# Up weights split by ScalarE, sigma first on GpSimd, loads on two queues, filler products respread

## The edit

The raw up weights are loaded once. ScalarE copies them into the float32r tile piece by piece, at fixed places of its program, and GpSimd's converting loads of the up weights are gone. GpSimd computes sigma before it subtracts anything. The parameters `pa` come by ScalarE's queue, and the weight loads on the sync queue no longer wait for the context. GpSimd's sixth subtraction and the loads of the down weights' high parts wait for the first weighted pair instead of the routing weights. The transposes of the routing weights stand behind pair 6, and the filler products are 12, 2, 1, 3, 3 instead of 8, 6, 1, 0, 0.

```diff
--- before.py
+++ after.py
@@ -107,14 +107,15 @@
 
 AHEAD = 14
 UP_AFTER = {1: 14, 2: 15, 3: 16}
-ROUTED_WEIGHTS = 9
+ROUTED_WEIGHTS = 6
 SHARED_WEIGHTS = 2
 SQ_EARLY = 5
 SQ_LEAD = 6
 HI_LEAD = 4
 G_LEAD = 2
-WARM = [8, 6, 1, 0, 0]
+WARM = [12, 2, 1, 3, 3]
 UP_LO_EARLY = 4
+UP_HI_AFTER = {1: 5, 2: 6, 3: 7}
 LO_LAG = 3
 NG_T = 5
 OWN = 10
@@ -281,7 +282,7 @@
                                                           ("ident", "zero", "half", "cmat", "cblk", "blk"))
         s_ctxv, s_kcb = sem("s_ctxv"), sem("s_kcb")
 
-        l_uphi = [sem(f"l_uphi{c}") for c in range(len(UP_CHUNKS))]
+        s_uphi = [sem(f"s_uphi{p}") for p in range(len(UP_PIECES))]
         s_uplo = [sem(f"s_uplo{p}") for p in range(len(UP_PIECES))]
         s_dnlo = [sem(f"s_dnlo{p}") for p in range(len(DN_PIECES))]
         l_dnhi = [sem(f"l_dnhi{c}") for c in range(len(DN_CHUNKS))]
@@ -321,7 +322,7 @@
 
             for c in within(UP_PIECES[p], UP_CHUNKS):
                 eng.wait_ge(l_up[c], 16)
-                eng.wait_ge(l_uphi[c], 16)
+            eng.wait_ge(s_uphi[p], 1)
             eng.tensor_tensor(up_lo[:, UP_PIECES[p], :], up_raw[:, UP_PIECES[p], :],
                               up_hi[:, UP_PIECES[p], :].bitcast(F32), ALU.subtract).then_inc(s_uplo[p], 1)
 
@@ -341,10 +342,9 @@
 
         @block.sync
         def _(sp):
-            for dst, src, s in ((pa_s, pa, l_pa), (x_s, x_tok, l_x), (xT, xT_in, l_xT), (mask_u8, mask, l_mask)):
+            for dst, src, s in ((x_s, x_tok, l_x), (xT, xT_in, l_xT), (mask_u8, mask, l_mask)):
                 sp.dma_start(dst[:], src).then_inc(s, 16)
 
-            sp.wait_ge(l_ctx, 16)
             for c, units in enumerate(UP_CHUNKS):
                 sp.dma_start(up_raw[:, units, :], up[:, units, :]).then_inc(l_up[c], 16)
             for c, units in enumerate(DN_CHUNKS):
@@ -378,29 +378,17 @@
             pool.wait_ge(s_ve, 1)
             pool.tensor_tensor(rstd1[:], ve[:], neg_half[:], ALU.pow).then_inc(s_rstd1, 1)
 
-            def up_high(c):
-
-                pool.dma_start(up_hi[:, UP_CHUNKS[c], :], up[:, UP_CHUNKS[c], :]).then_inc(l_uphi[c], 16)
-
-            pool.wait_ge(l_ctx, 16)
-            up_high(0)
-            up_high(1)
-            up_low(pool, 0)
-            up_high(2)
-            up_high(3)
-
             pool.wait_ge(s_var, 1)
             pool.tensor_tensor(sigma[:], var_s[:], pos_half[:], ALU.pow).then_inc(s_sigma, 1)
 
             pool.wait_ge(s_rz, 1)
-            up_high(4)
-            for p in range(1, UP_LO_EARLY):
+            for p in range(UP_LO_EARLY):
                 up_low(pool, p)
 
             pool.wait_ge(s_v2, 1)
             pool.tensor_tensor(rstd2[:], v2[:], neg_half[:], ALU.pow).then_inc(s_rstd2, 1)
 
-            pool.wait_ge(s_comb, NT)
+            pool.wait_ge(s_g[0], PAIR)
             up_low(pool, UP_LO_EARLY + 1)
             for c, units in enumerate(DN_CHUNKS):
                 pool.dma_start(dn_hi[:, split(units), :], dn[:, units, :]).then_inc(l_dnhi[c], 16)
@@ -423,10 +411,16 @@
 
         @block.scalar
         def _(act):
-            for dst, src, s in ((ctxT, ctxT_in, l_ctx), (pb_s, pb, l_pb)):
+            for dst, src, s in ((pa_s, pa, l_pa), (ctxT, ctxT_in, l_ctx), (pb_s, pb, l_pb)):
                 act.dma_start(dst[:], src).then_inc(s, 16)
             act.preload_act_table_set("exp_and_others")
 
+
+            def up_high(p):
+
+                for c in within(UP_PIECES[p], UP_CHUNKS):
+                    act.wait_ge(l_up[c], 16)
+                act.copy(up_hi[:, UP_PIECES[p], :], up_raw[:, UP_PIECES[p], :]).then_inc(s_uphi[p], 1)
 
             act.wait_ge(l_ctx, 16)
             act.copy(ctxT_v[:].rearrange("p i b (t k) -> p i b t k", t=2),
@@ -439,6 +433,7 @@
 
             act.wait_ge(s_qTp, 1)
             act.copy(qT[:], qT_ps).then_inc(s_qT, 1)
+            up_high(0)
             act.wait_ge(s_mTp, 1)
             act.wait_ge(s_tg, 1)
             act.activation(mT[:, 0:H], mT_ps[:, 0:H], ACT.Copy, scale=tg[:, 0:1]).then_inc(s_mT, 1)
@@ -452,6 +447,8 @@
                 act.copy(vw[:, 2 * i:2 * i + 2, :], vw_ps[i]).then_inc(s_vw, 1)
 
             values(0)
+            up_high(1)
+            up_high(2)
 
             for t in range(NT):
                 if t == 2:
@@ -465,6 +462,7 @@
                 act.wait_ge(s_pTp, i + 1)
                 act.copy(pT[0:SEQ, i, 0, :], pT_ps[i][0:SEQ]).then_inc(s_pT0, 1)
 
+            up_high(3)
             act.wait_ge(s_bias, 1)
             for i in range(2):
                 act.wait_ge(s_x2c, i + 1)
@@ -474,6 +472,7 @@
                 act.activation(x_sq[:, HALF[i]], x2h_ps[i], ACT.Square, bias=bias_c[:]).then_inc(s_xsq, 1)
 
             act.preload_act_table_set("sigmoid_and_others")
+            up_high(4)
 
             def relu(j):
                 act.wait_ge(s_h, j + 1)
@@ -496,6 +495,8 @@
             done = 0
             for j in range(1, AHEAD):
                 relu(j)
+                if j in UP_HI_AFTER:
+                    up_high(UP_HI_AFTER[j])
                 if j == SHARED_WEIGHTS + 1:
 
                     act.wait_ge(s_wshp, 1)
```

## The program it belongs to

```python
scores = (q @ k.T) / sqrt(128)
scores = (scores - mean(scores)) / (std(scores, ddof=1) + 1e-8)       # per query
attn = softmax(scores + where(mask, -1e-32, 0))
x = x + tanh(g_xattn) * (tile(attn @ v, 16) @ Wout + bout)            # q from layernorm(x), k and v from ctx
xf = layernorm(x)
combine = top-8 sigmoid weights of 64 experts, within the best 4 of 8 groups, scaled
routed = sum over e of combine[:, e] * (relu(xf @ up[e])**2 @ down[e])   # up 128 x 64, down 64 x 128
shared = relu(xf @ shared_up)**2 @ shared_down                        # 128 x 256, 256 x 128
out = x + tanh(g_ffn) * (routed + shared)
```

## Baseline

| | us |
|---|---|
| median of 3 runs | 97.15 |
| lowest and highest run | 96.3, 97.24 |
| span of the profiled execution, slowest of 8 cores | 95.8 |
| spans of the 8 cores | 92.9 to 95.8 |
| busy TensorE, VectorE, ScalarE, GpSimd | 82.1, 57.4, 42.6, 33.3 |
| matmuls of line 740 (`keep_warm`), 15 records | 6.3 |

### Profiler output for the unedited kernel

The page is one execution under the profiler, slowest core; times in us unless marked ns, Lnnn a source line. Parts: engine busy times, 40 slices in busy tenths (PEclk is TensorE's granted clock), DMA queues, the critical chain, the costliest instruction groups (busy, mean ns, idle before and its releaser), DMA issues.

```text
span 95.8 us, 1059 instructions; the slowest of 8 cores (92.9 to 95.8 us)
## 1 busy us (share of the span) xinstructions
PE 82.1 (86%) x323; PEld 58.4 (61%) x323; DVE 57.4 (60%) x135; ACT 42.6 (44%) x61; POOL 33.3 (35%) x51
## 2 busy tenths in 40 slices
PE   6997868950789999999999999999999777777990
PEld 2335647720467997988888885665587444444860
DVE  5206422003722518896990990767889999999651
ACT  3310032200639005746999988957799800000000
POOL 6002600086664400002999508595222222220000
PEclk9999555579555555599999999999999999999999
DMA  0889999999993000000298004164956555664003
GB/s 15 160 258 272 271 303 287 302 370 323 295 261 114 0 0 3 0 0 0 29 330 298 7 3 176 43 219 157 322 181 219 219 219 221 243 241 171 0 0 110
DMA packets 5477, 15.91 MB, mean 166 GB/s; under 512 B 864, under 2 KB 1376, under 8 KB 5472
## 3 DMA queue, kind: packets, MB, share of 16 engines
q0 software_dynamic: 2880, 10.09, 31.7%
q1 hardware_dynamic: 2304, 5.29, 18.4%
q10 hardware_dynamic: 288, 0.46, 1.8%
HBM read 9.29 MB, written 0.26 MB: 100 GB/s over the span
## 4 chain that ended last, share of the span: by engine, by line
PE 50%; DMA 16%; DVE 16%; issue 7%; POOL 5%; ACT 3%; SPq 0%; DVEq 0%; POOLq 0%; ACTq 0%
PE banks L848 10%; DMA up_hi<-in_up 10%; PE banks L854 9%; PE banks L849 9%; DVE g_lo L630 8%; DMA x_s<-in_x_tok 6%; PE banks L880 5%; PE banks L822 4%; DVE own L623 3%; PE banks L871 2%; PE banks L892 2%; PE banks L900 2%; POOL up_lo L325 1%; PE banks L811 1%; POOL up_hi L383 1%
## 5 line engine op out<-in xcount | busy, mean ns | idle before, releaser
L325 POOL TENSOR_TENSOR up_lo<-up_raw,up_hi 128x512 fp32r<-128x512 f32 (+1 forms) x7 | 9.9, 1434 | 21.9 <-DVE vw L709 11.8
L848 PE MATMUL banks<-x_hi,up_hi 128*128 128x512 f32 x34 | 16.4, 482 | 0.6 <-ACT x_hi L471 0.6
L623 DVE TENSOR_TENSOR own<-own,banks 128x1024 f32<-128x1024 f32 x11 | 13.1, 1214 | 5.0 <-ACT own L491 5.0
L487 ACT ACTIVATE own<-banks 128x1024 f32<-128x1024 f32 x13 | 13.1, 1037 | 6.2 <-PE banks L854 6.1
L849 PE MATMUL banks<-x_hi,up_lo 128*128 128x512 f32 x34 | 14.3, 422 | 0.0
L854 PE MATMUL banks<-x_lo,up_hi 128*128 128x512 f32 x34 | 14.3, 427 | 0.0
L491 ACT ACTIVATE own<-own 128x1024 f32<-128x1024 f32 x13 | 13.5, 1062 | 0.0
L892 PE MATMUL banks<-g_lo,dn_hi 128*128 128x512 f32 x24 | 8.3, 426 | 3.6 <-DVE g_lo L630 3.6
L630 DVE TENSOR_TENSOR g_lo<-own,g_hi 128x1024 fp32r<-128x1024 f32 x8 | 9.9, 1250 | 0.0
L888 PE MATMUL banks<-g_hi,dn_hi 128*128 128x512 f32 x24 | 9.9, 412 | 0.0
L889 PE MATMUL banks<-g_hi,dn_lo 128*128 128x512 f32 x24 | 9.5, 397 | 0.0
(11 more groups left out here) (152 smaller groups left out, 122.0 us busy)
## 6 DMA issues: line engine op xcount, KB each, us to landing
g_hi<-own POOLq DMA_DIRECT2D x8, 512.0 KB, 2.9
dn_raw<-in_dn SPq DMA_DIRECT2D x4, 512.0 KB, 14.4
g_hi<-up_raw POOLq DMA_DIRECT2D x4, 512.0 KB, 2.9
dn_hi<-in_dn POOLq DMA_DIRECT2D x3, 512.0 KB, 5.1
up_raw<-in_up SPq DMA_DIRECT2D x2, 512.0 KB, 7.9
up_hi<-in_up POOLq DMA_DIRECT2D x2, 512.0 KB, 6.8
up_raw<-in_up SPq DMA_DIRECT2D x1, 640.0 KB, 10.0
up_hi<-in_up POOLq DMA_DIRECT2D x1, 640.0 KB, 6.8
```

What stands on the lines that cost most here:

```text
L325: eng.tensor_tensor(up_lo[:, UP_PIECES[p], :], up_raw[:, UP_PIECES[p], :], up_hi[:, UP_PIECES[p], :].bitcast(F32), ALU.subtract).then_inc( ...
L487: act.activation(act_t[j], h_ps[SLOT_OF[j]], ACT.Relu).then_inc(s_relu, 1)
L623: dve.tensor_tensor(act_t[j], act_t[j], weight.unsqueeze(1).to_broadcast([P, PAIR, NTOK]), ALU.mult).then_inc(s_g[j], PAIR)
L848: pe.matmul(h, up_hi[:, i, :], x_hi[:], start=True, stop=False)
```

## Expected

The prediction took a chain, not an engine, as the bound: late sigma delays the exponentials and x_hi. From 97.15 us it took 3.4 us for the earlier x_hi and 1.3 us for the clock: 92.4 us, between 89.8 and 95.0.

## On the chip

Run time went down by 5.1%.

The changed kernel took 94.16 us (median of 5 runs, 91.82 to 94.28), the kernel before 97.15 us (median of 5, 96.3 to 97.58). The ratio is 0.9487, with an interval of 0.9396 to 0.9578. The ratio leaves out the runs in which the cores of one die lagged behind at a lower clock, so it belongs to the runs of 91.82 and 92.32 us and not to the median; the two medians differ by 3.0 us, 3.1%.

| | before | after |
|---|---|---|
| span of the slowest core, us | 95.8 | 89.4 |
| spans of the 8 cores, us | 92.9 to 95.8 | 85.4 to 89.4 |
| mean span of the 8 cores, us | 94.26 | 87.56 |
| granted clock, by core | 0.855 to 0.890 | 0.904 to 0.960 |
| busy ScalarE, GpSimd on the slowest core, us | 42.6, 33.3 | 46.7, 30.0 |

A forecast was written before the change was run, and what follows sets the result against it.

The forecast's parts named there:

- The bound: a chain through the wait for sigma, ahead of x_hi, and an unchanged tail: Around the change: a chain binds, not an engine; sigma, taken up at 21.90 us, delays the exponentials, on which x_hi hangs.
- Sigma at about 15 us: On GpSimd: with 2.2 MB of converting loads out of the front, sigma can be there at about 15 us.
- The exponentials held next by ScalarE's copy of vw and two casts behind it, 1.2 us: On ScalarE: two casts behind the copy, an estimated 1.2 us together, start the exponentials at about 19.8 us, 3.9 us earlier.
- Six fillers in the score chain give back 0.5 us: In the score chain: six filler products, partly in idle time, give back an estimated 0.5 us.
- 3.4 us by x_hi: From sigma to x_hi: net gain of 3.4 us, all on the path, since what follows hangs on x_hi.
- The clock behind x_hi, 1.3 us, limited by ScalarE at 20.5 us from the scores to the end of relu 13: Up products: full clock lets them run ahead until ScalarE limits them; worth up to 2.7 us, one half counted, 1.3 us.
- The fillers hold the clock: On TensorE, at half speed from 24 to 41 us: the shorter wait and the fillers may hold its clock at full.
- The routing weights behind pair 6 save little: On VectorE: earlier routed weights save little, as it would only wait longer for square 5; no size given.

## Looking back

### Why the prediction came out right, with one term far off

The main cause of the gain is that sigma no longer waits for a load. Before, GpSimd reached it at 21.3 us (mean of the cores), 8.4 us after its input was there, because it stood in program order behind a subtraction that needed a converting load of weights. On the slowest core of the kernel before, sigma starts at 21.90 behind these two rows, the subtraction and the issue of further loads:

```profile
19.58 1.26 POOL L325 TENSOR_TENSOR up_lo<-up_raw,up_hi 128x512 fp32r<-128x512 f32 x1 [8.32 <-DMA up_hi<-in_up]
20.79 1.11 POOL L383 DMA_DIRECT2D up_hi<-in_up  x2
```

With that one instruction moved ahead, and nothing else changed, the kernel took 91.4 us instead of 97.78, ratio 0.937. The whole change has 0.949; with its new filler products taken back it has 0.923. So the early sigma gives 6.3%, the rest of the change without the fillers adds a further 1.4% (the two intervals, 0.931 to 0.943 and 0.915 to 0.931, just touch; which part of the rest gives it, no run separates), and the fillers take 2.6% back. Each ratio is taken against runs of the kernel before on the same chip.

- *The bound: a chain through the wait for sigma, ahead of x_hi, and an unchanged tail.* Right. The last relu to the end took 28.1 us before and after.
- *Sigma at about 15 us.* It started at 15.3 in the mean and took 1.0 us. That it came near 15 is partly luck: the new fillers had pushed its input back, and with the old ones it started at 12.9. Either way the exponentials no longer waited for it.
- *The exponentials held next by ScalarE's copy of vw and two casts behind it, 1.2 us.* Right. The casts took 1.14 us, and the exponentials start 1.5 us behind the copy of vw, where without casts it was 0.5 us.
- *Six fillers in the score chain give back 0.5 us.* This is the term that was mis-sized. Each three took 1.3 to 1.4 us on the chain at the lower clock level, 1.2 GHz, and hardly any of it lay in idle time: var_s came 2.4 us later (15.08 against 12.66 in the mean with the old fillers). On six of the eight cores a part came back, since the clock was full again for the eight matmuls of the values (`vw`) behind it, which took 1.99 us instead of the 3.46 to 3.78 us with the old fillers; on the slowest core they took 3.20 us. In the mean the exponentials came 1.3 us later and the scores 1.9 us. With those six alone taken out of the change the kernel took 91.3 us; with the six in and only the first four fillers moved back it took 94.15 us, on the same chip.
- *3.4 us by x_hi.* The exponentials came 3.3 us earlier in the mean, but as two misses that cancelled: 4.6 us without the new fillers, where 3.9 were forecast, less 1.3 for the fillers instead of 0.5. At x_hi it was 4.4 us, since the stretch from the exponentials to x_hi took 2.7 us instead of 3.8, with the clock mostly full there.
- *The clock behind x_hi, 1.3 us, limited by ScalarE at 20.5 us from the scores to the end of relu 13.* The size was too small and partly in the wrong place: 1.1 us ahead of x_hi, 1.4 us between x_hi and the scores, 0.9 us behind them. The limit itself was near: the two cores whose clock was full all through took 20.95 us behind the scores. (The prediction's own numbers, 23.6 less 20.5, give 3.1 us and not 2.7, and half of that 1.5 instead of 1.3.) The six others took 22.5 to 22.7, since the clock dropped once more at the start of the up products, and ScalarE waited for the second of them, on the slowest core 1.49 us:

```profile
33.44 1.02 ACT L486 ACTIVATE own<-banks 128x1024 f32<-128x1024 f32 x1 [1.49 <-PE banks L855]
```

- *The fillers hold the clock.* Not for the time of the kernel: with the old ones the cores' clock was 0.920 to 0.940, and in the kernel before the new ones left the time as it was (ratio 0.998). They raised it on some cores, and not on the slowest.
- *The routing weights behind pair 6 save little.* Right: put back behind pair 9, the weighting of pair 5 starts at 54.28 instead of 54.02.

The sum, 92.4 us, is a ratio of 0.951, and 0.949 was measured, but not because the terms were right. The mean span fell by 6.7 us where 4.7 were forecast: 3.3 us by the exponentials (3.4 forecast) and 3.4 us behind them (1.3 forecast). The time fell by less, since it goes by the slowest core, and with the new fillers the slowest core lags: over the five runs of the changed kernel its span is 90.8 us in the mean and the span of all cores 87.8 us, over the four runs with the old fillers 88.05 and 86.6 us. By the median of all its runs, 94.16 us, the gain is 3.0 us. What was not tried: the changed kernel with sigma behind the first subtraction. There the high part comes from ScalarE early (cast at 12.54 us on the slowest core), so the order inside GpSimd's program should matter much less; that is argued only.

### What to carry to other kernels

Look for a tiny operation of the critical chain that stands, on an in-order engine, behind a wait for bulk data. Moving it needed no other change here; of a wait of 8.4 us the exponentials got back 5.3 us, until ScalarE's copy of vw held them, and the time fell by 6.4 us. The same pattern was seen with rstd of the second layer norm in the kernel with sigma alone moved, which waited behind two bulk subtractions; moving that was not tried. Filler products were free only while the chain waited for something else (the kernel before with the new fillers, ratio 0.998). In front of small products that others wait for, three of them added 1.3 to 1.4 us to the chain at the low clock; some cores won a part of it back by an earlier full clock, the slowest did not. Judge them by the slowest core, and again after every change that removes a wait nearby.

### What the runs showed of the hardware

**Fillers spread the cores apart.** In the changed kernel two cores kept the full clock from 15 us on and ended at 85.4 and 85.7 us; the slowest dropped again at 27 us and ended at 89.4. With the old fillers the cores lay between 84.4 and 87.1, none of them at the full clock all through. Over all runs the fastest core took about the same with both, 84.8 and 84.7 us in the mean, and the slowest 90.8 and 88.05 us. The eight matmuls of the values (`vw`) show the difference, first on core 0 and then on the slowest core of the changed kernel:

```profile
17.24 1.99 PE L805 MATMUL banks<-m,ctxT_v 128*128 128x256 f32 x8 [0.35 <-ACT m L441]
```

```profile
17.08 3.20 PE L805 MATMUL banks<-m,ctxT_v 128*128 128x256 f32 x8 [0.24 <-ACT m L441]
```

Why some cores got the clock back early and the slowest did not, no run tells. The clock row of core 0, to be read beside that of the slowest core in the section on the result:

```profile
PEclk9998555999999999999999999999999999999999
```

**VectorE and GpSimd slow each other down.** The weighting of pair 0 reads two operands from SBUF. Before, on the slowest core, it overlapped GpSimd's subtraction at 44.89, the issue of loads behind it and the two subtractions from 47.80 to 51.39; with the change those wait for it. The row of before, and that of the changed kernel:

```profile
45.46 4.79 DVE L621 TENSOR_TENSOR own<-own,ctxT 128x512 f32<-128x512 f32 x2 [0.65 <-ACT ctxT L502]
```

```profile
39.61 1.29 DVE L622 TENSOR_TENSOR own<-own,ctxT 128x512 f32<-128x512 f32 x2 [0.34 <-ACT ctxT L503]
```

4.79 us against 1.29 us for the same two instructions. GpSimd loses as well when VectorE is there first. On core 1 of the kernel before, the weighting started 0.16 us ahead and took its 1.28 us, and the subtraction took 2.28 us, where it took 1.30 us on the slowest core:

```profile
44.71 1.28 DVE L621 TENSOR_TENSOR own<-own,ctxT 128x512 f32<-128x512 f32 x2
44.87 2.28 POOL L325 TENSOR_TENSOR up_lo<-up_raw,up_hi 128x512 fp32r<-128x512 f32 x1 [11.63 <-DVE vw L709]
```

The Trainium skill, GPSIMD Engine Reference, "Key points", says that GpSimd shares its SBUF interfaces with VectorE, with contention for VectorE instructions that take two SBUF inputs; the rows agree. The shorter weighting brought the kernel nothing, since VectorE had time to spare there (2.5 us idle before the next weighting).

**A third clock value on one chip.** In the two kernels that ran on the other chip, the granted clock of all eight cores stayed at about 0.8 for 9 to 15 us in the middle, between the two levels of 0.5 and 1.0. The slowest core of the changed kernel with fillers 8, 6, 1, 3, 3, TensorE busy throughout:

```profile
52.00:56.00 4.00, 4.00 (x13) 2.48 (x12) 0.72 (x1) 3.45 (x4) 2.10 (x2) 0.81 0.36 131
```

From the end of relu 13 to the start of relu 16 took 8.55 to 10.0 us on 14 of their 16 cores, and 8.3 us on every core of five of the other six profiles. With sigma alone moved it took 8.3 to 10.2 us at a clock of 1.0, so the length by itself does not show the lower clock. The Trainium skill, TensorE: Matmul & The Clock Gate, "Part 1: The HAM clock gate", describes a peak-current limiter that takes a die to 13/16 of the clock once three of its cores run dense matmuls, and holds it while the load lasts; the value of 0.81 agrees. The rest does not: on this chip the clock was back at 1.0 from about 60 to 65 us on with TensorE still busy, and in the profiles of the other six kernels, with all eight cores as busy, the clock row stays at 9 from about 43 us to the end. Here the measurement decides; why only that chip showed it no run tells.
